# Another order of the opening and of the first two groups in a fused attention kernel

**Trace summary.** How to read it: one execution, slowest core, us unless ns; L and a number is a source line. 1 busy time by engine, 2 the same in 40 slices (tenths; PEclk the granted TensorE clock), 3 DMA queues, 4 the chain that set the end, 5 groups by cost and what they waited for, 6 DMA issues and landing times.

```text
span 1131.6 us, 28897 instructions
## 1 busy us (share of the span) xinstructions
PE 1111.8 (98%) x6639; PEld 991.7 (88%) x6639; DVE 881.1 (78%) x1863; ACT 731.3 (65%) x1678; POOL 716.5 (63%) x894
## 2 busy tenths in 40 slices
PE   8889999999999999999999999999999999999997
PEld 7778988888988998898898899889889889988986
DVE  6567778778877877887787787787778778778776
ACT  5566666676666666667666666666766666666663
POOL 6655766666676676666667667666766766665560
PEclk9999999999999999999999999999999999999999
DMA  7655344444434435444443443444444344343320
GB/s 242 216 159 136 96 120 120 107 121 122 115 101 119 120 98 129 114 102 125 117 119 97 125 120 98 118 120 108 119 123 118 97 120 121 87 106 110 101 78 29
DMA packets 199625, 132.77 MB, mean 117 GB/s; under 512 B 153640, under 2 KB 157992, under 8 KB 199600
## 3 DMA queue, kind: packets, MB, share of 16 engines
q1 hardware_dynamic: 194048, 114.90, 37.1%
q0 software_dynamic: 5120, 16.78, 5.2%
q10 hardware_dynamic: 432, 0.80, 0.2%
HBM read 123.99 MB, written 8.40 MB: 117 GB/s over the span
## 4 chain that ended last, share of the span: by engine, by line
PE 94%; DVE 3%; POOL 1%; issue 1%; ACT 1%; DMA 0%; POOLq 0%; DVEq 0%; ACTq 0%
PE bT L576 12%; PE bO L420 9%; PE bO L421 9%; PE bO L422 9%; PE bQ L422 8%; PE bQ L420 8%; PE bQ L421 8%; PE two_banks L421 7%; PE two_banks L422 6%; PE two_banks L420 6%; PE bK L422 3%; PE bK L420 3%; PE bK L421 3%; PE bW L551 2%; PE bK L563 1%
## 5 line engine op out<-in xcount | busy, mean ns | idle before, releaser
L723 ACT ACTIVATE pt<-bT 128x512 fp32r<-128x512 f32 x321 | 190.7, 595 | 200.5 <-PE bT L576 200.5
L1162 DVE CUSTOM_DVE_ANT_0 pr<-two_banks,mask,small 128x640 f32<-128x640 f32 x256 | 225.4, 880 | 55.2 <-PE two_banks L422 53.2
L1024 DVE TENSOR_TENSOR pt<-bT,pt 128x512 fp32r<-128x512 f32 x321 | 220.2, 687 | 44.1 <-ACT pt L723 38.8
L860 ACT ACTIVATE pr<-pr,small 128x640 f32<-128x640 f32 x256 | 211.3, 825 | 6.8 <-DVE small L1162 6.8
L1488 POOL TENSOR_SCALAR small<-small 128x1 f32<-128x1 f32 x64 | 15.1, 236 | 250.6 <-ACT kwork L853 250.3
L576 PE MATMUL bT<-ident,pr 128*128 128x128 f32 x1280 | 171.3, 273 | 1.0 <-DVE pt L1024 1.0
L420 PE MATMUL two_banks<-kT,qT 128*128 128x320 f32 x512 | 163.0, 318 | 2.4 <-DVE qT L1024 1.5
L421 PE MATMUL two_banks<-kT,qT 128*128 128x320 f32 x512 | 158.0, 309 | 0.0
L422 PE MATMUL two_banks<-kT,qT 128*128 128x320 f32 x512 | 157.7, 308 | 0.0
L576 PEld LDWEIGHTS bT<-ident,pr 128*128 128x128 f32 x1280 | 147.1, 140 | 10.2 <-DVE pt L1024 1.2
L420 PE MATMUL bO<-pt,vs 128*128 128x512 f32 x315 | 123.3, 391 | 0.7 <-DVE acc L1184 0.7
(11 more groups left out here) (282 smaller groups left out, 2819.0 us busy)
## 6 DMA issues: line engine op xcount, KB each, us to landing
xs<-xT_scratch SPq DMA_DIRECT2D x62, 512.0 KB, 4.5
kraw<-in_kc SPq DMA_DIRECT2D x1024, 16.0 KB
mask<-mask_scratch SPq DMA_DIRECT2D x64, 256.0 KB, 3.7
rope<-rope_scratch SPq DMA_DIRECT2D x62, 256.0 KB, 3.9
wraw<-in_wo SPq DMA_DIRECT2D x31, 256.0 KB, 2.6
wraw<-in_wq SPq DMA_DIRECT2D x28, 256.0 KB, 2.6
wraw<-in_wkv SPq DMA_DIRECT2D x28, 128.0 KB, 2.4
out<-acc SPq DMA_DIRECT2D x8, 256.0 KB, 2.7
```

What stands on the lines that cost most here:

```text
L723: return nc.scalar.activation(dst, src, ACT.Copy)
L860: nc.scalar.activation(pr[:, h, :], pr[:, h, :], ACT.Exp, bias=mins[:, h:h + 1], scale=-1.0, accum_out=sums[:, m, h:h + 1]).then_inc(exp_d ...
L1024: return nc.vector.tensor_tensor(dst, src, hi.bitcast(FP32), ALU.subtract)
L1162: nc.vector.tensor_tensor_reduce(out=pr[:, h, :].rearrange("p (a n) -> p a n", a=2), in0=bS, in1=mask[:, m, :].rearrange("p (a n) -> p a n ...
```

**Starting point.**

- time, median of 3: 1133.72 us
- profiled execution, its own time: 1133.49 us
- its span in the trace: 1131.6 us
- TensorE (PE) busy: 1111.8 us, 98%
- PE's weight loads (PEld) busy: 991.7 us, 88%
- VectorE (DVE) busy: 881.1 us, 78%
- ScalarE (ACT) busy: 731.3 us, 65%
- GpSimd (POOL) busy: 716.5 us, 63%
- chain that ended last, by engine: PE 94%; DVE 3%; POOL 1%; issue 1%; ACT 1%

**Task.**

```python
# first layer, with its own residual: low-rank experts, two gated ones per row's language
x = x + (x @ W.T + 2 * lora(x, gates(x @ Wr.T + 5 * onehot(language)), A, B))
# second layer: attention
q, k, v = x @ Wq.T, x @ Wk.T, x @ Wv.T            # (8, 128, 32 | 8 | 8, 128)
q, k = rope(rmsnorm(q) * qw, pos), rope(rmsnorm(k) * kw, pos)   # pos = cached length + token
k_all = concat(k_cache[block_table], k)            # 512 + 128 keys
v_all = concat(v_cache[block_table], v)
p = softmax(where(valid, q @ k_all.T / sqrt(128), -1e30))
return x + (p @ v_all) @ Wo.T
```

**Patch.** In the opening, row 7's `base` goes ahead of row 6's, and the turned queries of group 0 (`q_T(-1, 1)`) go ahead of the last low-rank products. On ScalarE the sine's table is loaded by a small activation ahead of the first `x1_out`, the key copy goes there too, the sine and cosine go between the `x1_out`, and the return to the exponential's table goes behind the `x1_hi`. In the first group the next key and value projection and the sixth row's turning go ahead of the turned queries, and row 7's turning goes into the second group. SyncE issues the weights of step 1 ahead of the second group's key loads, and ScalarE takes them earlier. GpSimd adds all four identities in one go.

```diff
--- before.py
+++ after.py
@@ -338,6 +338,11 @@
                 sp.dma_start(wraw[:, 0, QW:QW + 2 * HD],
                              wkv[at(s + PAIRS)].rearrange("a p n -> p (a n)")).then_inc(wqkv_in, 16)
 
+            def load_next_wqkv(s):
+                wait(sp, wq_lo, s)
+                wait(sp, wkv_lo, s)
+                load_wqkv(s)
+
             def load_wo(s):
                 sp.dma_start(wraw[:, 1, 0:QW], wo[at(s + PAIRS)].rearrange("a p n -> p (a n)")).then_inc(wo_in, 16)
 
@@ -352,9 +357,11 @@
                     b = ((t + 1) % PAIRS) * 2 + j
                     load_x(b, j)
                     load_tables(b, j)
+                    first = isinstance(t, int) and t == 0
+                    if first and j == 1:
+                        load_next_wqkv(t + 1)
                     wait(sp, kc_lo, g + 1)
                     load_keys((t + 1) // PAIRS, b, j)
-                    first = isinstance(t, int) and t == 0
                     if first and j == 0:
 
                         sp.wait_ge(first_wo_lo, REP)
@@ -362,10 +369,8 @@
                         load_mask(1, 1)
                         for b2 in range(4, ROWS):
                             store_x1(b2)
-                    if j == (1 if first else 0) and wqkv_on:
-                        wait(sp, wq_lo, t + 1)
-                        wait(sp, wkv_lo, t + 1)
-                        load_wqkv(t + 1)
+                    if j == 0 and wqkv_on and not first:
+                        load_next_wqkv(t + 1)
                     if j == 1 and wo_on:
                         wait(sp, wo_lo, t)
                         load_wo(t)
@@ -615,6 +620,8 @@
             def turn(t, wqkv_on, wo_on, j0=0):
                 for j in range(j0, 2):
                     scores(t, j, 0)
+                    if isinstance(t, int) and t == 0:
+                        x1_T(7)
                     out_proj(t, j, 3, False, -2)
                     probs_T(t, j, 3, -1)
                     probs_T(t, j, 4, -1)
@@ -644,13 +651,12 @@
                 x1_T(4)
                 x1_T(5)
                 scores(0, 0, 2)
-                q_T(0, 0)
                 x1_T(6)
+                kv_proj(0, 0, True)
                 probs_T(0, 0, 0)
                 probs_T(0, 0, 1)
                 scores(0, 0, 3)
-                x1_T(7)
-                kv_proj(0, 0, True)
+                q_T(0, 0)
                 probs_T(0, 0, 2)
 
             for b in range(ROWS):
@@ -668,13 +674,13 @@
                 x1_T(b)
             kv_proj(-1, 0, False)
             q_proj(-1, 1, False)
+            base(7)
             base(6)
-            base(7)
             k_new_T(-1, 1)
+            q_T(-1, 1)
             lora(7)
             lora(6)
             kv_proj(-1, 1, False)
-            q_T(-1, 1)
             first_group()
             turn(0, True, True, 1)
             with pe.Fori(1, STEPS) as t:
@@ -921,14 +927,13 @@
                 x1_hi(4)
                 x1_hi(5)
                 k_cache_hi(0, 0)
-                values_new_hi(0, 0)
-                exps(0, 0, 2)
-                q_T_hi(0, 0)
                 x1_hi(6)
                 probs_hi(0, 0, 0)
+                exps(0, 0, 2)
                 probs_hi(0, 0, 1)
+                q_T_hi(0, 0)
+                values_new_hi(0, 0)
                 exps(0, 0, 3)
-                x1_hi(7)
                 kv_out(0, 0)
                 probs_hi(0, 0, 2)
                 wqkv_take(0)
@@ -938,6 +943,8 @@
                     probs_hi(t, j, 3, -1)
                     k_square(t, j)
                     probs_hi(t, j, 4, -1)
+                    if isinstance(t, int) and t == 0:
+                        x1_hi(7)
 
                     first = isinstance(t, int) and t == 0
                     if j == 1 and wqkv_on and not first:
@@ -952,6 +959,8 @@
                     k_cache_hi(t, j)
                     q_T_hi(t, j)
                     values_new_hi(t, j)
+                    if j == 1 and wqkv_on and first:
+                        wqkv_take(1)
                     probs_hi(t, j, 0)
                     if j == 0 and wo_on:
                         wo_take(t - 1)
@@ -960,21 +969,22 @@
                     probs_hi(t, j, 2)
                     exps(t, j, 3)
                     kv_out(t, j)
-                    if j == 1 and wqkv_on and first:
-                        wqkv_take(1)
-
-            for b in range(4):
-                x1_out(b)
+
+            nc.scalar.activation(spare, half[:, 0:1], ACT.Sin)
             k_cache_hi(-1, 1)
+            x1_out(0)
+            x1_out(1)
 
             act.wait_ge(c_lo, 2)
             act.wait_ge(angle_ready, 1)
             nc.scalar.activation(sint, ang, ACT.Sin).then_inc(sin_ready, 1)
+            x1_out(2)
+            x1_out(3)
             act.wait_ge(cosarg_ready, 1)
             nc.scalar.activation(cost, turns, ACT.Sin).then_inc(cos_ready, 1)
-            nc.scalar.activation(spare, half[:, 0:1], ACT.Exp)
             for b in range(4):
                 x1_hi(b)
+            nc.scalar.activation(spare, half[:, 0:1], ACT.Exp)
 
             act.wait_ge(mrow_out, 16)
             kv_out(-1, 0)
@@ -985,10 +995,10 @@
             for h in range(REP):
                 first_wo_take(h)
             k_new_hi(-1, 1)
+            q_T_hi(-1, 1)
             x1_out(7)
             x1_out(6)
             kv_out(-1, 1)
-            q_T_hi(-1, 1)
             first_group()
             turn(0, True, False, 1)
             with act.Fori(1, STEPS - 1) as t:
@@ -1266,17 +1276,16 @@
                 k_rope(0, 0)
                 head_min(0, 0, 1)
                 q_sum(0, 0)
-                q_add(0, 0)
                 k_new_lo(0, 0)
                 x1_lo(4)
                 x1_lo(5)
                 head_min(0, 0, 2)
+                q_add(0, 0)
+                probs_lo(0, 0, 0)
+                head_min(0, 0, 3)
                 q_T_lo(0, 0)
                 x1_lo(6)
-                probs_lo(0, 0, 0)
                 probs_lo(0, 0, 1)
-                head_min(0, 0, 3)
-                x1_lo(7)
                 probs_lo(0, 0, 2)
 
             def turn(t, j0=0):
@@ -1284,6 +1293,8 @@
                     head_min(t, j, 0)
                     probs_lo(t, j, 3, -1)
                     probs_lo(t, j, 4, -1)
+                    if isinstance(t, int) and t == 0:
+                        x1_lo(7)
                     add_out(t, j, 3, -2)
                     sum_inverses(t, j)
                     k_rope(t, j)
@@ -1525,11 +1536,9 @@
                         wqkv_rest(t + 1)
                     values_cache_lo(t, j)
 
-            add_identity(0)
+            for c in range(KT):
+                add_identity(c)
             lengths()
-            add_identity(1)
-            add_identity(2)
-            add_identity(3)
             page_rows()
             table_weights()
             gather_values(0, 0, 0)
```

**Effect.** About level: a run takes 0.48% less time than it did.

The changed kernel takes 1128.32 us (median of 5 runs, 1126.77 to 1130.45) against 1133.72 us before (also 5 runs, 1133.57 to 1134.26): ratio 0.9952, 95% interval 0.9941 to 0.9963. The profiled execution took 1128.32 us with a span of 1126.4 us, 5.2 us less than the span before.

A forecast was written before the change was run, and what follows sets the result against it. TensorE, busy 98% of the span, was taken to bound the kernel; 8.5 us of waits plus 1.7 us of clock make 10.2 us, less 1.5 us lost: net 8.7 us, 1125.0 us, range 1122.5 to 1128.5.

The forecast's parts named there:

- The first key projection's wait of 1.9 us: Opening: TensorE's wait for row 0's turned x, behind two ScalarE table loads of 1.28 us each, should all but vanish.
- The clock's 1.7 us: Behind the first wait: granted mean of 0.83 over 10 us, 1.7 us lost, expected back as the wait goes.
- Row 7's base ahead of row 6's: Opening: keeps TensorE from waiting for the rope tables, as row 6 needs the bank holding the cosine; no separate size.
- turning queries early covers 1.5 us: Opening: turning queries ahead of the low-rank products covers the 1.5 us wait before the first scores.
- Other work covers 1.7, 1.0 and 2.4 us in the first groups: Work placed in front covers 1.7 us at row 7's turning, 1.0 at the fifth transpose, 2.4 before turned queries.
- one wait going by earlier weights: Of the 2.4 us before turned queries, one wait comes from GpSimd splitting late weights, now issued before the keys.
- one wait of about 1.5 us: Second group's queries turned after the first's last scores: next scores wait for copy and subtraction, 1.5 us lost.
- the 10.2 us that the prediction counted as won: Whole forecast gain before the loss: 8.5 us of TensorE waits plus 1.7 us of clock.
- Slower if the keys come late for ScalarE and the clock falls twice: Step 1's weights hold keys back, ScalarE's copies are late, clock falls twice at 1.7 us each: 1137 us; slower 0.03.

**Why the prediction was right in direction and too high in gain.**

The kernel became 5.4 us faster, to 1128.32 us; the forecast was 8.7 us, to 1125.0 us, with a range that ends 0.2 us above what was measured. **The main cause of the gain is the opening:** with its reordering alone, the first two groups left as they were, the kernel took 1128.48 us against 1133.60 us before, 5.1 us less, and 5.1 us is also what the forecast gave these edits (1.9, 1.7 and 1.5 us). All other edits together were forecast at 3.6 us (1.7, 1.0 and 2.4 won, 1.5 lost) and gave 0.3: what they won and what they lost were about equal.

- *The first key projection's wait of 1.9 us vanishes as the two table loads leave the path.* Right. The loads now run at 27.49 and 38.75 us, and the projection follows the transposes without a wait. The Trainium skill, ScalarE: Activation LUTs, What ACT_TABLE_LOAD costs, gives about 1283 ns for a load and about 1380 ns more for a drain at a switch to another set. For the load the trace agrees, 1.28 us each; a drain it doesn't show, as ScalarE's next instruction starts 0.02 us or less behind either load and the one before ends as close ahead of it.
- *The clock's 1.7 us come back with that wait.* Right: the granted clock from 40 to 50 us rose from 0.83 to 1.00. With ScalarE's list alone changed it also stayed at 1.00, and the kernel took 1131.92 us, 2.1 us faster: 1.9 and 1.7 us won, 1.4 us lost to a new wait.
- *Row 7's base ahead of row 6's spares a wait for the rope tables; turning queries early covers 1.5 us.* Right: with ScalarE's list alone changed row 6's base waited 1.41 us and the first scores 1.50 us; with TensorE's order as well, neither waited.
- *Other work covers 1.7, 1.0 and 2.4 us in the first groups, one wait going by earlier weights.* Right as to those waits: none is left. With the weights put back behind the keys the wait before turned queries returned at 1.72 us and the kernel took 1130.00 us. Weights ahead had a price of their own, 0.63 us for TensorE, because ScalarE stood 1.99 us for them in front of a copy of probabilities.
- *Against it: one wait of about 1.5 us, queries turned only after group 0's last scores.* **This is the step that failed.** That wait came, at 1.07 us. But four more stood behind it, 0.53, 1.10, 0.33 and 0.48 us (scores, values, the turned new key, scores), and with the 0.63 us above and 0.60 us in the opening the cost was 4.7 us where 1.5 were forecast: the 10.2 us that the prediction counted as won, less 4.7, are 5.5, and 5.4 were measured. The prediction asked of SyncE's list only whether the next weights would hold the keys back, and took it that all else would keep pace. The mask of group 1, which VectorE adds to the scores, and the store of row 4's turned x stand there behind 16 key loads that take 8.1 us to issue. Before, that mask was issued 11 us ahead of its use. With TensorE 8 us earlier and SyncE 1.9 us later, it was issued 1.4 us before VectorE was free for it, landed 4.6 us after its issue began, and VectorE stood idle for 3.24 us. With first weights and mask ahead of the keys and the store in their middle, the kernel took 1125.69 us, 8.3 us faster than before, and the four waits were gone; so late transfers (weights, mask and store together) cost the change 2.9 us by the medians and 2.8 us by the two profiles.
- *GpSimd's identities were not priced at all.* Adding all four before the lengths and the page table delays the page table, hence SyncE's whole list. With GpSimd's old order in the changed kernel the mask's source was stored at 14.12 us instead of 16.54 us and the time was 1126.70 us, 6.9 us faster than before: about 1.5 us were lost here. 0.6 us of them stood before the first low-rank product, as VectorE, busy with the rope tables' angles (one instruction took 3.00 us instead of 1.40), came to its operand later.
- *Slower if the keys come late for ScalarE and the clock falls twice.* It didn't happen in the changed kernel; no wait for keys reached TensorE. The clock's part was seen where mask, weights and row 4's store all stood ahead of the keys, so that the other stores were heaped before the next x: in an execution of 1130.15 us TensorE waited 4.0 us for x and the clock fell to 0.83 over 10 us; the median was 1131.49 us.

What stays open is how much of the 2.9 us the late SyncE list owes to GpSimd and how much to its own order: the two cures were not run together, and with the same GpSimd list the mask's source was stored at 16.54 us in one profile and at 15.65 us in another. Nor is it shown how the 2.9 us divide among weights, mask and store.

**What to carry to other kernels.**

When a change brings the bounding engine forward, list what each DMA queue must deliver in that stretch and by when, with the issue time of what stands ahead of it; here a mask issued 11 us ahead of its use became the bound when TensorE gained 8 us, as its issue slipped by 1.9 us and it took 4.6 us to land. In a serial issue list, put one small transfer that a busy engine needs ahead of many whose use is far, but not a store where the list must wait for its data: with weights and mask ahead of the keys, the kernel took 1131.49 us with row 4's store ahead of them too and 1125.69 us with it in their middle. Judge each part of a bundle alone, since here one part gave nearly all and the rest cancelled.

**What the runs showed of the hardware.**

A VectorE instruction took ten times as long where it fell beside GpSimd's work. The first half of the key rotation (128x128, two SBUF operands) took 3.36 us in the changed kernel, ending 0.15 us after the second of two GpSimd multiplications of 1.3 us, and 0.35 us in the kernel with mask and store brought forward, where it ran ahead of them. It happened again in two other profiles: 3.38 us with GpSimd's old order, and 3.40 us, for the second half, with the next weights put back behind the keys, each ending 0.16 us after the second multiplication. The Trainium skill, SBUF — State Buffer, Who interferes with whom, says that a VectorE instruction with two SBUF inputs contends with a GpSimd instruction that reads SBUF, and that the order of issue decides which of two blocks. The trace agrees as to the blocking. As to the order, the records show VectorE's start 0.67 us ahead of the first multiplication, but 0.49 us into GpSimd's issue of an indirect DMA; which of these held it first, no run separates. So being late has a second price: the work slides beside another engine's and takes longer.

The granted clock fell to 0.83 over 10 us in the kernel before, around a wait of 1.9 us behind a row of transposes (TensorE's passes slowed at 40.65 us, 1.4 us after the wait had ended, and from 42 to 44 us it was 0.50, the lower of its two levels), and around the wait of 4.0 us in the run with the heaped stores, where key projections' passes took 0.41 us instead of 0.28. It stayed at 1.00 with ScalarE's list alone changed, through two waits of 1.4 and 1.5 us ten microseconds apart, and in the kernel before through a later wait of 1.7 us. So two of these waits were followed by slow passes, and the others were not; what the fall depends on besides a wait's length, these runs don't show.
